# Moving the sums of x, the products of lone rows and the norm steps within a graph network kernel's first stage

## The diff under test

Before, the sum of x is one chain of four transfers (one copy, three that accumulate) into one buffer; it becomes two chains of two, into two buffers that are reduced together, issued after loads 11, 12, 18 and 19 instead of beside loads 4 to 11. The reduction moves from behind product 27 to behind product 34. The lone rows of the first span are added in the second span after tile 7. Residuals go behind loads 36, 55 and 63 (before: 27, 45 and 61). `att_inverse` of spans 0, 1, 2 goes behind products 44, 78, 104 (before 37, 69, 101), and `att_shift` behind products 72, 100, 118 (before 60, 92, 120). The rows of f and the splitting of x (`Y_AT`) come somewhat later, and one load of inlayer2 waits for the first adjacency load.

```diff
-        x_wide = work[:, 5 * SPAN:6 * SPAN]
+        x_wide = [work[:, (4 + half) * SPAN:(5 + half) * SPAN] for half in range(2)]
+        x_wide_all = work[:, 4 * SPAN:6 * SPAN]
...
-        LIMITS_AT = 30
-        RESIDUAL_AT = (27, 45, 61)
+        LIMITS_AT = 38
+        RESIDUAL_AT = (36, 55, 63)
+        SUM_X_LOADS = (11, 12, 18, 19)
         FIRST_GROUPS = 5
+        ALONE_GROUPS = 2
...
             for c in range(SPANS):
+                if c == 2:
+                    sp.wait_ge(adj_in[0], 16)
                 sp.dma_start(in2[:, c, :, :], in2_t[:, c, :, :]).then_inc(in2_in[c], 16)
...
-                if k >= 1:
-                    pool.wait_ge(x_wide_in, 16 * k)
-                pool.dma_start(x_wide.rearrange("p (t d) -> p t d", t=CHUNK_TILES),
+                if k < 2:
+                    pool.wait_ge(v_done, 1)
+                else:
+                    pool.wait_ge(x_wide_in[k - 2], 16)
+                pool.dma_start(x_wide[k % 2].rearrange("p (t d) -> p t d", t=CHUNK_TILES),
                                x_nodes[:, k * CHUNK_TILES:(k + 1) * CHUNK_TILES, :],
-                               accum_op=ALU.add if k >= 1 else ALU.bypass).then_inc(x_wide_in, 16)
+                               accum_op=ALU.add if k >= 2 else ALU.bypass).then_inc(x_wide_in[k], 16)
...
-            add_x(0)
-            for load in range(4, 8):
+            for load in range(4, 10):
                 load_adj(load)
-            add_x(1)
-            load_adj(8)
-            load_adj(9)
-            add_x(2)
             pool.wait_ge(f_row_done, QUADS)
             for load in range(10, LOADS):
                 if load == 14:
                     pool.wait_ge(y_ready, T)
                 load_adj(load)
-                if load == 11:
-                    add_x(SPANS - 1)
+                if load in SUM_X_LOADS:
+                    add_x(SUM_X_LOADS.index(load))
...
                 if c == 0:
                     act.wait_ge(norms_done, 1)
+                else:
+                    act.wait_ge(h1_ready, SPAN_TILES * c)
...
-            SUM_X_AT = 27
+            SUM_X_AT = T + 2
...
-            COLS_AT = {0: 2, 1: 3, 3: 4, 5: 5, 8: 6, 10: 7}
-            R_AT = {1: 1, 4: 2, 8: 3, 12: 4}
-            Y_AT = {0: 0, 1: 2, 2: 4, 3: 6, 4: 8, 5: 10, 6: 12, 7: 14, 9: 16, 10: 18, 11: 20, 12: 22, 13: 24, 14: 26, 15: 28, 16: 30}
-            JOIN_AT, SHIFT_AT = 5, {1: 28, 2: 28, 3: 24}
+            COLS_AT = {0: 2, 1: 3, 5: 4, 7: 5, 9: 6, 11: 7}
+            R_AT = {1: 1, 4: 2, 9: 3, 13: 4}
+            Y_AT = {0: 0, 1: 2, 2: 4, 3: 6, 4: 8, 5: 10, 6: 12, 7: 14, 10: 16, 11: 18, 12: 20, 13: 22, 15: 24, 16: 26, 17: 28,
+                    18: 30}
+            JOIN_AT, SHIFT_AT = {T + 12: 0, 2 * T + 14: 1, 3 * T + 8: 2}, {2 * T + 8: 0, 3 * T + 4: 1, 3 * T + 22: 2}
...
-                    if n == T + 10:
+                    if n == T + 8:
                         norm_steps()
...
-                    if n == T + 30:
+                    if n == 2 * T + 12:
                         part_scale_steps()
...
-            TURN_AFTER = {0: 3, 1: 4, 3: 5, 6: 6, 8: 7}
-            ROW_AFTER = {3: 6, 4: 7}
+            TURN_AFTER = {0: 3, 3: 4, 5: 5, 7: 6, 9: 7}
+            ROW_AFTER = {1: 4, 2: 5, 4: 6, 6: 7}
...
                 if c >= 2:
-                    pe.wait_ge(h1_ready, SPAN_TILES * (c - 1))
-                groups = FIRST_GROUPS if c == 0 else 1
+                    pe.wait_ge(att_scaled, SPAN_TILES * (c - 1))
+                groups = (FIRST_GROUPS, ALONE_GROUPS, 1, 1)[c]
...
+                    if c == 1 and j == ALONE_GROUPS * UNROLL - 1:
+                        alone(0)
...
+                if c >= 1:
+                    alone(c)
```

More of the change, by code:

```diff
@@ L211, in gnn_kernel @@
         y_ready = sem("y_ready")
-        x_wide_in = sem("x_wide_in")
+        x_wide_in = [sem(f"x_wide_in{k}") for k in range(SPANS)]
         x_summed = sem("x_summed")
@@ L551, in _ @@
             f_row(3)
-            f_row(4)
             e_and_r(2)
             y_high(2)
+            f_row(4)
             f_row(5)
@@ L567, in _, with alone_and_squares @@
             fix_u(1)
[L568 to L574, removed]
+            def alone_and_squares():
+                act.wait_ge(x_summed, 1)
+                nc.scalar.mul(alone_x[:, 0, 0:D], x_alone[:, 0:D], ALONE_X).then_inc(alone_high_ready, 1)
+                act.wait_ge(y_high_ready, T)
+                act.wait_ge(x_alone_ready, 1)
+                nc.scalar.mul(x_alone[:, 0:D], x_alone[:, 0:D], ALONE)
+                nc.scalar.activation(y_squares, y_parts[:, :, 0, 0:D], ACT.Square, accum_out=limits[:, 4:5])\
+                    .then_inc(y_squared, 1)
+            alone_and_squares()
             def att_root(c):
@@ L853, in sum_x @@
             def sum_x():
-                dve.wait_ge(x_wide_in, 16 * SPANS)
-                nc.vector.reduce_sum(x_alone[:, 0:D], x_wide.rearrange("p (t d) -> p d t", t=CHUNK_TILES), AX.X)\
+                for k in (2, 3):
+                    dve.wait_ge(x_wide_in[k], 16)
+                nc.vector.reduce_sum(x_alone[:, 0:D], x_wide_all.rearrange("p (t d) -> p d t", t=2 * CHUNK_TILES), AX.X)\
                     .then_inc(x_summed, 1)
@@ L903, in _ @@
                         flag_steps()
[L904 to L908, removed]
+                    if n in JOIN_AT:
+                        att_inverse(JOIN_AT[n])
+                    if n in SHIFT_AT:
+                        att_shift(SHIFT_AT[n])
             dve.wait_ge(att_done, SPANS)
@@ L1244, in weigh, with alone @@
                 last.then_inc(weight_used, 1)
-            TURN_AFTER = {0: 3, 1: 4, 3: 5, 6: 6, 8: 7}
-            ROW_AFTER = {3: 6, 4: 7}
+            def alone(c):
+                if c == 0:
+                    pe.wait_ge(const_ready, 5)
+                    pe.wait_ge(x_alone_ready, 1)
+                for t in range(SPAN_TILES):
+                    for q in range(2):
+                        last = mm(att_acc(c, t), alone_row, alone_x[:, q, :], start=False, stop=False,
+                                  skip_group_check=True)
+                last.then_inc(att_done, 1)
+            TURN_AFTER = {0: 3, 3: 4, 5: 5, 7: 6, 9: 7}
+            ROW_AFTER = {1: 4, 2: 5, 4: 6, 6: 7}
             warm(WARM[1])
@@ L1257, in _ @@
             turn_f(2)
-            f_row(4)
-            f_row(5)
             for c in range(SPANS):
```

## The program it belongs to

```
in_fts = inlayer2 @ W1.T
f1 = in_fts @ w2 + b2 ; f2 = in_fts @ w3 + b3
logits = adj * (f1[:, None] + f2[None, :])
coefs = softmax(leaky_relu(logits, 0.01) - 1e9 * (1 - (adj > 0)), axis=1)
x = layernorm(x + coefs @ x)
```

## Where the time went without the edit

| what | value |
|---|---|
| median time (3 runs) | 956.47 us (956.02 to 956.95) |
| profiled execution: own time, span | 957.05 us, 955.3 us |
| TensorE matmul busy | 932.7 us (98%) |
| VectorE busy | 430.7 us (45%) |
| weighting L713, 128 tiles | 160.3 us busy, 1280 ns each, 10.9 us idle before it |
| software DMA queue (adjacency, sums of x, residuals) | 20.45 MB, 20.5% of 16 engines' span |
| GpSimd's issue of the sums of x (L424) | waits 34.5 us for earlier ones, 3 times |
| mean granted TensorE clock | 0.993 |

### One profiled run, no edit

One profiled execution on the slowest core, in us unless ns is written; L12 is line 12 of the kernel. 1 busy time (PEld: TensorE's weight loads), 2 busy tenths in 40 slices (PEclk: granted clock), 3 DMA queues, 4 the chain that ended last, 5 costly groups with the idle time before them and its releaser, 6 DMA issues.

```text
span 955.3 us, 21835 instructions
## 1 busy us (share of the span) xinstructions
PE 932.7 (98%) x9820; PEld 846.3 (89%) x9820; DVE 430.7 (45%) x1006; ACT 150.1 (16%) x416; POOL 52.2 (5%) x86
## 2 busy tenths in 40 slices
PE   9989999987999999999999999999999999999997
PEld 5879999987888889999999999999999999988886
DVE  4989999964465646111121221212213344343233
ACT  5514413045211110000000000000000000000000
POOL 2133232100000000000000000000000000000000
PEclk9999999997999999999999999999999999999999
DMA  9999999920000000000000000000000000000000
GB/s 298 148 127 106 117 106 117 116 45 3 1 1 2 1 2 1 1 1 1 1 1 1 2 1 1 1 1 1 1 1 1 2 1 1 1 13 12 23 23 23
DMA packets 24753, 31.21 MB, mean 33 GB/s; under 512 B 1504, under 2 KB 22496, under 8 KB 24160
## 3 DMA queue, kind: packets, MB, share of 16 engines
q0 software_dynamic: 18416, 20.45, 20.5%
q1 hardware_dynamic: 5968, 9.44, 2.7%
q10 hardware_dynamic: 288, 0.13, 0.1%
HBM read 78.25 MB, written 2.10 MB: 84 GB/s over the span
## 4 chain that ended last, share of the span: by engine, by line
PE 91%; DMA 4%; issue 2%; DVE 1%; ACT 0%; POOL 0%; SPq 0%; DVEq 0%; POOLq 0%
PE bank L1409 59%; PE bank L1355 12%; PE bank L1240 5%; PE bank L1243 5%; PE bank L1242 5%; PE bank L1419 3%; DMA work<-x_nodes 3%; PE bank L1318 1%; PE bank L1332 1%; PE bank L1349 1%; DMA adj<-adj_blocks 1%; DMA adj<-in_t 1%; DVE work L713 1%; PE bank L1287 0%; POOL adj L417 0%
## 5 line engine op out<-in xcount | busy, mean ns | idle before, releaser
L1409 PE MATMUL bank<-work,adj 128*128 128x256 f16 x5120 | 580.5, 273 | 0.0
L1409 PEld LDWEIGHTS bank<-work,adj 128*128 128x128 fp8e4 x5120 | 501.2, 98 | 56.8 <-DVE work L1096 0.3
L1149 DVE SCALAR_TENSOR_TENSOR h<-bank,scales,h 128x256 f32<-128x256 f32 x64 | 31.0, 484 | 340.3 <-ACT h L681 340.3
L1240 PE MATMUL bank<-xh,work 128*128 (+1 forms) x1024 | 175.4, 220 | 6.0 <-DVE work L713 5.6
L1242 PE MATMUL bank<-xh,work 128*128 (+1 forms) x1024 | 175.3, 220 | 0.0
L1243 PE MATMUL bank<-xh,work 128*128 (+1 forms) x1024 | 175.3, 220 | 0.0
L713 DVE SCALAR_TENSOR_TENSOR work<-h,r_words,adj 128x1024 f32<-128x1024 f32 x128 | 160.3, 1280 | 10.9 <-DMA adj<-adj_blocks 3.5
L1355 PE MATMUL bank<-work,adj 128*128 128x257 f16 x1024 | 118.3, 274 | 0.6 <-DVE work L1013 0.6
L1355 PEld LDWEIGHTS bank<-work,adj 128*128 128x128 fp8e4 x1024 | 100.3, 98 | 15.2 <-DVE work L1013 0.9
L1240 PEld LDWEIGHTS bank<-xh,work 128*128 128x128 f16 x1024 | 100.2, 98 | 8.1 <-issue 7.6
L1242 PEld LDWEIGHTS bank<-xh,work 128*128 128x128 f16 x1024 | 100.2, 98 | 1.5 <-issue 1.4
(11 more groups left out here) (168 smaller groups left out, 430.1 us busy)
## 6 DMA issues: line engine op xcount, KB each, us to landing
adj<-adj_blocks POOLq DMA_DIRECT2D x64, 256.0 KB, 19.9
adj<-in_t SPq DMA_DIRECT2D x4, 1024.0 KB, 8.8
adj<-x_nodes SPq DMA_DIRECT2D x4, 512.0 KB, 15.4
work<-x_nodes POOLq DMA_DIRECT2D x4, 512.0 KB, 10.3
out<-h SPq DMA_DIRECT2D x7, 256.0 KB, 2.3
tmp<-x_nodes POOLq DMA_DIRECT2D x3, 512.0 KB, 18.0
tmp<-x_nodes SPq DMA_DIRECT2D x1, 512.0 KB, 3.4
th<-theta SPq DMA_DIRECT2D x1, 320.0 KB, 23.6
```

The lines of the kernel that those rows point to most:

```text
L1149: last = stt(new_b3[:, 2 * pair:2 * pair + 2, :], sums(n)[pair][:, :, 0, :], scale, low_sums(n, pair), ALU.mult, ALU.add)
L1240: mm(att_acc(c, t), top, y_top, start=(first and t % PER_BANK == 0), stop=False, skip_group_check=True)
L1409: last = mm(sums(n)[u // 2][:, u % 2, :, :].rearrange("p q d -> p (q d)"), adj3[:, j, t * P:(t + 1) * P], src[:, j, :, :].rearrange("p q d ...
```

## On the chip

New time over old: 1.0061, so slower.

The changed kernel took 962.29 us (median of 4 runs, 961.14 to 963.54) against 956.25 us before in the same session (4 runs, 956.0 to 956.95): a ratio of 1.0061, with a 95% interval of 1.0045 to 1.0076. It is 6.0 us slower. The profiled execution took 962.94 us with a span of 961.1 us.

What follows compares the result with a forecast made beforehand. Late weighted rows bound the kernel up to about 72 us, then TensorE's pace of 1.35 us a tile. The second scale's lateness adds 8.2 us whatever was gained early: 965 us predicted, range 951.5 to 970.

Steps and rivals of the forecast that it cites:

- The residual's landing, counted back from the end of the transfers: DMA queue: with its end unchanged, the second span's residual, now behind load 55, lands near 175 us.
- The scale's time and TensorE's restart: Second span: scale ready near 181.5 us, 6.3 us after the residual's landing; TensorE starts tile 101 near 183.4 us.
- the cover that the four slots of weighted tiles between the two engines give: Between VectorE and TensorE at the second scale: slots cover only some 4 us of VectorE's wait of 10 or more.
- What is gained early doesn't matter, the scale sets the end: End of the first layer: 219.7 us where it was 211.49, so 8.2 us more, whatever was gained early.
- The early gain of 3 to 5 us: Up to about 72 us: adjacency loads land sooner, returning 3 to 5 of TensorE's 5.6 us of waits for VectorE's products.
- The later reduction is off TensorE's path: Early part: the reduction of the sums of x, moved later, does not hold up TensorE; no size given.
- 27 tiles at 1.35 us behind the restart: End of the first layer: from 183.4 us TensorE needs 27 tiles, 36.3 us, to reach 219.7.
- the cost of the clock: TensorE after the gap at the second scale: so long a gap may lower the granted clock; no size given.
- The rest of the kernel stays as long: Behind the first layer: no further change counted, so the 8.2 us lost there carry to the whole time.
- The other outcome held possible, 952 us: the transfers finish sooner, no scale is late, and the early gain stands: Whole kernel: strongest way to the other side, about 952 us; the chance of a faster kernel was put at 0.21.
- its main term: Second span: VectorE's wait for the late scale holds TensorE up, ending at 219.7 instead of 211.49 us, 8.2 more.
- The two mistaken early steps: Early part: 3 to 5 us won by sooner adjacency loads, and the later reduction of x not delaying TensorE.

## Review

### Why the prediction was right in its main step, and where others failed

The main cause of the outcome: in the changed kernel VectorE asks for the second span's scale (the factor of its layer norm) behind product 100 of 128, and that scale isn't ready before 180 us, because the transfer that adds the span's residual was moved ten adjacency loads back in a DMA queue that is full until about 194 us. It landed at 174.12 us, where the kernel before first read it at 149.84. With these norm steps alone put into the kernel before, it took 966.54 us against 956.88; VectorE stood 10.48 us at that place, until 181.11 us. In the changed kernel it stood 4.80 us, until 180.40. The closing products of the first layer moved from 211.49 to 220.71 us. With the scale asked for seven products later and the sum of x landed sooner, TensorE didn't stop at 180 us and the kernel took 953.58 us. The residual put back alone was not tried.

- *The residual's landing, counted back from the end of the transfers.* The prediction let the end of the DMA traffic stand, since its bytes are the same, and counted back: eight loads of 2.5 us and one residual of 2.6 us give 175 us. It landed at 174.12. Putting the later of the sums of x two loads earlier in that queue moved the scale by 0.2 us only. Right, and it is what the forecast stood on: as long as this queue was full, the transfer landed by its place in it, 21.42 us after its issue. The bytes alone don't fix the end of the traffic, though: in an execution that had fallen 9.8 us behind by 100 us, the root of the second span was done at 183.8 us and not at 180.4.
- *The scale's time and TensorE's restart.* Forecast 181.5 and 183.4 us, measured 180.40 and 182.15. Right. So was the cover that the four slots of weighted tiles between the two engines give: VectorE stopped at 175.59 us and TensorE 4.0 us later, where some 4 were forecast.
- *What is gained early doesn't matter, the scale sets the end.* Right. With the sum of x landed sooner, TensorE was 97 matmuls, 5.4 us, further at 100 us, and the kernel took 962.85 us where the changed one took 962.29; VectorE's wait had grown from 4.80 to 10.07 us.
- *The early gain of 3 to 5 us.* This step failed. The changed kernel was 86 matmuls, 4.8 us, behind the kernel before at 100 us, and so VectorE stood less at the scale than the 10 us or more of the forecast. Even where the sum of x came in time, it was only 11 matmuls, 0.6 us, ahead. A gain was there at first. The busy time of the kernel before, then of the changed one (PE, PEld, DVE, ACT, POOL, clock, DMA share, GB/s), has TensorE 48 matmuls, 2.7 us, ahead at 70 us and 130 fewer in the 30 us behind:

```profile
0.00:70.00 70.00, 63.84 (x760) 52.07 (x760) 52.09 (x105) 31.01 (x83) 19.70 (x40) 1.00 1.06 193
70.00:100.00 30.00, 28.81 (x489) 28.18 (x490) 29.69 (x41) 10.03 (x17) 10.01 (x14) 1.00 1.12 112
```

```profile
0.00:70.00 70.00, 65.21 (x808) 54.13 (x809) 54.30 (x107) 30.93 (x82) 22.21 (x43) 1.00 1.06 187
70.00:100.00 30.00, 23.38 (x359) 22.16 (x357) 25.57 (x36) 5.89 (x11) 7.16 (x10) 0.89 1.11 123
```

- *The later reduction is off TensorE's path.* The prediction gave no reason for it. This step failed, and it is why the step above failed with the wrong sign. The queue that the forecast used for the residuals also holds the sums: the fourth landed at 78.8 us, VectorE had asked for it 4.1 us earlier, and the reduction of two buffers took 3.58 us where that of one had taken 1.93. TensorE had 2.8 us of finished tiles in hand (76.8 less 74.0) and stood 6.6 us, then ran some 4 us at half clock. With the sum landed before it was asked for, TensorE still stood 2.48 us behind the longer reduction. The landing could have been counted in the same manner as the residuals': 44 loads of 2.5 us and three residuals of 2.6 us before the end near 197.7 give 79.9 us, an estimate 1.1 us from the measured 78.8.
- *27 tiles at 1.35 us behind the restart.* It gave 219.7 us and 220.71 was measured. TensorE restarted 1.3 us sooner than forecast, so the term was too small by 2.3 us: 38.6 us (182.15 to 220.71) for 36.3. The larger part is the cost of the clock, which the prediction had named without a price: between 184 and 188 us, at a mean granted clock of 0.66, the changed kernel issued 50 matmuls, and 75 in the next 4 us at full clock, which is 1.4 us.
- *The rest of the kernel stays as long.* This failed too: 8.2 us were forecast for the first layer and with it for the whole; 9.2 were measured in the layer, but the whole kernel lost only 6.0, because TensorE's idle time between the last span and the next layer fell from 6.57 to 3.55 us. With the norm steps alone in the kernel before it stayed at 6.48; in all four kernels with the rest of the change it was 3.1 to 3.6. So it goes with that rest and not with the norm steps. Which of its lines does it was not tried, and the cause stays open. The page "Runtime: NRT & Kernel Launch" of the Trainium skill (section "Instruction fetch mechanics") says that a taken branch can have to wait for instructions to be fetched, and TensorE has a branch here, past a part of its program that these inputs don't need; the traces don't show what it waits for, so this stays a guess.
- *The other outcome held possible, 952 us: the transfers finish sooner, no scale is late, and the early gain stands.* The transfers didn't finish sooner. The time named there is nearly that of the kernel with both losses mended, 953.58 us, but by other means: its last span ended only 1.0 us sooner than before (210.45 against 211.49), and 3.0 us came from the shorter gap.

So the forecast of 965 us was 2.7 us above the measured time: its main term was of nearly the right size (8.2 us for 9.2), and a gain of 3 us was unforeseen. The two mistaken early steps didn't reach the end, since the later wait covered them; that they cost nothing in the sum was foreseen for a gain, and held for a loss too because the loss was smaller than the wait.

### What to carry to other kernels

When a DMA queue is full as this one was, count a transfer's landing by its place among the others, and do so for every transfer that a step is moved behind, the small ones too. Put a wait of the pacing engine behind that landing plus the work in between, and compare it with the slack that the buffers between two engines hold, here four slots. When two waits of an engine lie one behind the other, mending the first shows nothing while the second is absolute in time; test them together before an edit is thrown away.

### What the runs showed of the hardware that was not expected

- TensorE's idle time at the change of layers fell by 3 us (6.57 to 3.55) without an edit at that place, as told above.
- A reduction over a strided view of 2048 float32 per partition took 3.58 us and one over 1024 took 1.93 us; the 128x1024 weighting beside it takes 1.28 us.
- The kernels with the changed early part vary more. Of the ten runs of each of the two variants that ask for the scales later three were 3 to 5 us longer than the others (961.88 to 963.04 beside about 958; 956.51 to 957.63 beside about 953), while 19 runs of the kernel before stay within 2.0 us. In the one such execution that was profiled, TensorE's waits between 18 and 35 us hold a longer wait for a load of inlayer2 than in the changed kernel's profile, where the same wait was 1.1 us:

```profile
PE bank L1228 <- DMA adj<-in_t: 4.1, 1, 4.1
```

The change made one of these loads wait for the first adjacency load; whether that wait is the cause of the variation was not tried.
